# Graph attention in a two-layer decoder: turns by four heads of a graph, mix on four column tiles, and work moved into the drain

### What does this kernel compute?

```python
def gat_layer(x, adj, W, a_self, a_neigh, b):      # 8 heads of 32, 256 nodes
    feat = jnp.einsum('nf,hfo->hno', x, W)
    attn_self = jnp.einsum('hno,ho->hn', feat, a_self)
    attn_neigh = jnp.einsum('hno,ho->hn', feat, a_neigh)
    e = attn_self[:, :, None] + attn_neigh[:, None, :]
    e = jax.nn.leaky_relu(e, LRELU_ALPHA)
    e = e + MASK_VAL * (1.0 - adj)[None, :, :]
    alpha = jax.nn.softmax(e, axis=-1)
    out = jnp.einsum('hnm,hmo->hno', alpha, feat) + b[:, None, :]
    out = jnp.transpose(out, (1, 0, 2)).reshape(out.shape[1], -1)
    return jax.nn.elu(out)
...
x = _layernorm(x + _L0_xattn_ref(ctx_512, x, ...), axis=-1)   # vmap over 4 graphs
x = _layernorm(x + _L0_ffn_ref(x, ...), axis=-1)              # silu(x w1q) * (x w3q) @ w2q
```

### What was edited?

The head order becomes four heads of one graph, then four of the other. `gat_mix` runs once in four turns, on all four groups of 32 columns; `ptb` becomes two buffers of four turns each. The ELU steps follow by fours. Four folding pieces move from steps 54 to 57 to steps 60, 61, 64 and 65. The transposed output of pair 0, its residual, statistics and scaling, and the transposes and splitting of its normalized rows come two steps earlier. The first of the two early ffn chunks is issued at step 68, ahead of the last mix; the second stays behind it. GpSimd's `inverse_std(1, 0)` also moves from step 60 to 58.

```diff
--- before.py
+++ after.py
@@ -66,7 +66,7 @@
 FOLDS = {22: (0, "g", 0, 6), 23: (0, "g", 1, 7), 30: (0, "b", 0, 4), 31: (0, "b", 1, 4), 32: (0, "b", 2, 4),
          33: (0, "b", 3, 4), 35: (0, "c", 0, 5), 36: (0, "c", 1, 5), 38: (0, "c", 2, 6), 39: (0, "c", 3, 6),
          46: (1, "g", 0, 4), 47: (1, "g", 1, 5), 48: (1, "b", 0, 4), 49: (1, "b", 1, 4), 50: (1, "b", 2, 4),
-         51: (1, "b", 3, 4), 54: (1, "c", 0, 7), 55: (1, "c", 1, 7), 56: (1, "c", 2, 6), 57: (1, "c", 3, 6)}
+         51: (1, "b", 3, 4), 60: (1, "c", 0, 7), 61: (1, "c", 1, 7), 64: (1, "c", 2, 0), 65: (1, "c", 3, 0)}
 TERNARY_STEPS = {4: (0, 0), 6: (0, 1), 7: (0, 2), 9: (1, 0), 10: (1, 1), 12: (1, 2), 13: (2, 0), 14: (2, 1), 15: (2, 2)}
 NEG = -1e30
 
@@ -179,7 +179,7 @@
         mask = [carve(A1, 2048 + 1024 * i, TPP, D) for i in range(2)]
         sel_r = carve(RA, 4160, 2 * GH, P, rows=TR)
         nl = carve(A1, 6208, 2, 512)
-        eb, pb, ptb = carve(A1, 7232, 2, 512), carve(A1, 8256, 4, 512), carve(A0, 6144, 4, 512)
+        eb, pb, ptb = carve(A1, 7232, 2, 512), carve(A1, 8256, 4, 512), [carve(A0, a, 4, 512) for a in (0, 6144)]
         g_v, g_m = carve(A1, 11328, 2, D), carve(A1, 11840, 2, D)
         nmax_b, sum_b = carve(A1, 12352, 4, 2), carve(A1, 12360, 4, 2)
         trow = [carve(R1, 512 * i, PT, rows=TR) for i in range(2)]
@@ -204,7 +204,7 @@
         logits, gap, rank, combine = (carve(A1, 10240 + 64 * i, TILES, NE) for i in range(4))
         above, level = (carve(A1, 10496 + 256 * i, TPP * NE, NE).rearrange("p (t e) f -> p t e f", e=NE) for i in range(2))
         top, weight_sum = (carve(A1, 11008 + 8 * i, TILES) for i in range(2))
-        fold_g, fold_b = carve(A0, 0, 2, 512, rows=QCH), carve(A0, 1024, 512)
+        fold_g, fold_b = carve(A0, 2048, 2, 512, rows=QCH), carve(A0, 3072, 512)
         kv_cos, kv_sin = carve(Q0, 0, TILES, CTX), carve(Q0, 512, TILES, CTX)
 
         bank = [ctx.enter_context(nc.psum_tensor(f"bank{i}", [P, 512], F32)) for i in range(8)]
@@ -261,7 +261,7 @@
 
         def head_graph(n):
 
-            return 2 * (n % 16 // 4) + n % 2, n // 2 % 2
+            return 4 * (n % 16 // 8) + n % 4, n // 4 % 2
 
         def moved(by_dve, by_act, n):
             return (by_act if n % 2 else by_dve), n // 2 + 1
@@ -487,18 +487,16 @@
                                          pb[:, n % 4, s * S + mt * P:s * S + (mt + 1) * P])
                 last.then_inc(b_pt, 1)
 
-            def gat_mix(n):
-
-                lp, (h, j) = n // 16, head_graph(n)
-                b_ = 4 + 2 * (h // 4) + j
-                if h % 4 == 0:
-                    claim(b_, (b_m, 4 * lp + 2 * (h // 4) + j + 1))
-                pe.wait_ge(b_ev, n + 2)
+            def gat_mix(f):
+
+                lp, g, j = f // 4, f // 2 % 2, f % 2
+                ps = claim(4 + 2 * g + j, (b_m, f + 1))
+                pe.wait_ge(b_ev, 4 * f + 4)
                 for mt in range(2):
-                    for u in range(2):
-                        q = 32 * (h % 4 + u)
-                        last = pe.matmul(bank[b_][q:q + GO, 0:S], ft[lp % 2][:, 2 * j + mt, (h + u) * GO:(h + u + 1) * GO],
-                                         ptb[:, (n + u) % 4, mt * S:(mt + 1) * S], start=(mt == 0), stop=(mt == 1))
+                    for u in range(4):
+                        h = 4 * g + u
+                        last = pe.matmul(ps[32 * u:32 * u + GO, 0:S], ft[lp % 2][:, 2 * j + mt, h * GO:(h + 1) * GO],
+                                         ptb[f % 2][:, u, mt * S:(mt + 1) * S], start=(mt == 0), stop=(mt == 1))
                 last.then_inc(b_av, 1)
 
             def gat_out(p):
@@ -522,15 +520,17 @@
                         node_features(k // 16 + 1, FEATURE_STEPS[k % 16])
                     if k in FOLDS:
                         fold_queries(*FOLDS[k])
+                    if k == GN + 4:
+                        swiglu_in(0, (0,))
                     if 3 <= k < GN + 3:
                         gat_turn(k - 3)
-                    if 6 <= k < GN + 6 and k % 2 == 0:
-                        gat_mix(k - 6)
-                    if k == 48 + 11:
+                    if k >= 8 and k % 4 == 0:
+                        gat_mix((k - 8) // 4)
+                    if k == 48 + 9:
                         gat_out(0)
-                    if k == GN + 1:
+                    if k == GN - 1:
                         norm_transposes(1, 0, banks=(4, 5))
-                swiglu_in(0, range(2))
+                swiglu_in(0, (1,))
                 gat_out(1)
 
 
@@ -949,7 +949,7 @@
                 act.activation(nl[:, n % 2, :], bank[n % 2][:], ACT.Prelu, scale=0.2, alpha=5.0).then_inc(b_lr, 1)
 
             def stage_b():
-                for k in range(GN + 9):
+                for k in range(GN + 8):
                     if k + 1 < GN:
                         leaky(k + 1)
                     if 1 <= k <= GN:
@@ -962,14 +962,14 @@
                                                   ACT.Exp, bias=nmax_b[:, n % 4, s:s + 1], scale=-1.0,
                                                   accum_out=sum_b[:, n % 4, s:s + 1])
                         last.then_inc(b_exp, 1)
-                    n = k - 8
-                    if 0 <= n < GN and n % 8 in (5, 7):
-                        f = n // 8 * 2 + n // 2 % 2
+                    if k >= 11 and (k - 11) % 4 == 0 and k - 11 < GN:
+                        f = (k - 11) // 4
                         act.wait_ge(b_m, f + 1)
                         act.activation(g_m[:, f % 2, :], g_m[:, f % 2, :], ACT.Exp).then_inc(b_em, 1)
                     if k - 1 in FOLDS:
                         fold_queries(*FOLDS[k - 1])
-                    if k == GN + 2:
+                    if k == GN:
+                        act.wait_ge(b_av, GN // 4 - 1)
                         norm_moves(1, 0, banks=(4, 5))
                     if (k - 1) % 16 in FEATURE_STEPS and 0 <= (k - 1) // 16 < 3:
                         node_features((k - 1) // 16 + 1, FEATURE_STEPS[(k - 1) % 16])
@@ -1335,29 +1335,27 @@
                     n = k - 5
                     if 0 <= n < GN:
                         dve.wait_ge(b_pt, n + 1)
-                        if n >= 4:
-                            dve.wait_ge(b_av, n // 2 - 1)
-                        dve.tensor_copy(ptb[:, n % 4, :], bank[2 + n % 2][:]).then_inc(b_ev, 1)
-                    n = k - 7
-                    if 0 <= n < GN and n % 8 in (5, 7):
-                        lp, g, j = n // 16, n // 8 % 2, n // 2 % 2
-                        f = 4 * lp + 2 * g + j
-                        dve.wait_ge(b_av, n // 2 + 1)
+                        if n >= 8:
+                            dve.wait_ge(b_av, n // 4 - 1)
+                        dve.tensor_copy(ptb[n // 4 % 2][:, n % 4, :], bank[2 + n % 2][:]).then_inc(b_ev, 1)
+                    f = (k - 10) // 4
+                    if k >= 10 and (k - 10) % 4 == 0 and f < GN // 4:
+                        lp, g, j = f // 4, f // 2 % 2, f % 2
+                        dve.wait_ge(b_av, f + 1)
                         if f >= 2:
                             dve.wait_ge(b_h, f - 1)
                         ps = bank[4 + 2 * g + j][:, 0:S]
                         bias = gbias[:, 2 * (lp // 2) + g:2 * (lp // 2) + g + 1]
                         dve.tensor_scalar(g_v[:, j, :], ps, bias, 0.0, ALU.add, ALU.max)
                         dve.tensor_scalar(g_m[:, j, :], ps, bias, 0.0, ALU.add, ALU.min).then_inc(b_m, 1)
-                    n = k - 9
-                    if 0 <= n < GN and n % 8 in (5, 7):
-                        lp, g, j = n // 16, n // 8 % 2, n // 2 % 2
-                        f = 4 * lp + 2 * g + j
+                    f = (k - 12) // 4
+                    if k >= 12 and (k - 12) % 4 == 0 and f < GN // 4:
+                        lp, g, j = f // 4, f // 2 % 2, f % 2
                         dve.wait_ge(b_em, f + 1)
                         dve.wait_ge(b_m, f + 1)
                         dve.scalar_tensor_tensor(ht[lp % 2][:, g, j * S:(j + 1) * S], g_m[:, j, :], -1.0, g_v[:, j, :],
                                                  ALU.add, ALU.add).then_inc(b_h, 1)
-                    if k == GN + 3:
+                    if k == GN + 1:
                         x_rest(0, (4, 5))
                     if k == 2:
                         norm_stats(0, 1)
@@ -1365,9 +1363,9 @@
                         norm_scale(0, 1)
                     if k in TERNARY_STEPS:
                         ternary_weights(*TERNARY_STEPS[k])
-                    if k == 48 + 12:
+                    if k == 48 + 10:
                         norm_stats(1, 0)
-                    if k == 48 + 15:
+                    if k == 48 + 13:
                         norm_scale(1, 0)
 
             def weight_scales():
```

### Where does the old version spend its time?

The page is one execution under the profiler, slowest core; times in us unless marked ns, Lnnn a source line. Parts: engine busy times, 40 slices in busy tenths (PEclk is TensorE's granted clock), DMA queues, the critical chain, the costliest instruction groups (busy, mean ns, idle before and its releaser), DMA issues.

```text
span 735.2 us, 12751 instructions
## 1 busy us (share of the span) xinstructions
PE 645.0 (88%) x4118; PEld 488.0 (66%) x4118; DVE 475.6 (65%) x1478; ACT 395.9 (54%) x1176; POOL 266.7 (36%) x434
## 2 busy tenths in 40 slices
PE   6877789999977988788876779999999999999993
PEld 3455557878755864556654556677767888888882
DVE  2666988786787555878872366646576376554446
ACT  2513768787663335888974346645546264433220
POOL 0033876565552000445652234543344221112101
PEclk9979899999998999999987999999999999999997
DMA  8600034030030004000000000010000101100001
GB/s 227 222 1 0 2 76 141 1 101 2 1 143 1 1 1 172 1 2 1 2 1 1 1 1 1 1 45 0 1 1 1 44 1 44 44 1 1 1 0 57
DMA packets 7541, 24.77 MB, mean 34 GB/s; under 512 B 2125, under 2 KB 3085, under 8 KB 6861
## 3 DMA queue, kind: packets, MB, share of 16 engines
q1 hardware_dynamic: 7477, 23.97, 10.1%
HBM read 22.92 MB, written 1.05 MB: 33 GB/s over the span
## 4 chain that ended last, share of the span: by engine, by line
PE 69%; DVE 16%; ACT 8%; issue 6%; DMA 1%; POOL 1%; DVEq 0%; POOLq 0%; SPq 0%; ACTq 0%
PE bank L847 11%; PE bank L342 10%; PE bank L860 5%; PE bank L372 5%; PE bank L748 5%; PE bank L767 4%; PE bank L791 4%; PE bank L500 3%; PE bank L550 3%; ACT A L1076 3%; PE bank L476 2%; DVE stat L1226 2%; PE bank L393 2%; DVE A L1331 2%; PE bank L620 1%
## 5 line engine op out<-in xcount | busy, mean ns | idle before, releaser
L342 PE MATMUL bank<-ident,A 128*128 128x128 f32 x864 | 124.3, 282 | 23.1 <-POOL A L1715 7.6
L342 PEld LDWEIGHTS bank<-ident,A 128*128 128x128 f32 x864 | 99.9, 145 | 45.8 <-issue 19.9
L1715 POOL TENSOR_SCALAR A<-A 128x256 f32<-128x256 f32 x128 | 83.9, 668 | 62.2 <-DVE A L1322 61.6
L1102 ACT ACTIVATE A<-bank,A 128x256 f32<-128x256 f32 x128 | 59.0, 475 | 55.4 <-DVE A L1537 55.4
L1742 POOL TENSOR_SCALAR A<-A,sum_d 128x128 f32<-128x128 f32 (+1 forms) x128 | 57.8, 472 | 80.7 <-DVE sum_d L1500 80.6
L1742 POOL TENSOR_SCALAR A<-A 128x256 f32<-128x256 f32 x128 | 59.8, 482 | 67.3 <-DVE A L1531 67.1
L1537 DVE TENSOR_REDUCE A<-bank 128x2 f32<-128x512 f32 x64 | 43.1, 680 | 44.7 <-PE bank L767 44.7
L847 PE MATMUL bank<-RF 128*128 128x512 f32 x288 | 67.9, 391 | 0.0
L1692 POOL TENSOR_SCALAR veps<-mean_var 128x4 f32<-128x4 f32 x12 | 3.7, 311 | 171.8 <-DVE mean_var L1229 171.7
L961 ACT ACTIVATE A<-A 128x256 f32<-128x256 f32 x128 | 63.4, 499 | 0.9 <-DVE A L1331 0.9
L949 ACT ACTIVATE A<-bank 128x512 f32<-128x512 f32 x64 | 38.0, 595 | 44.6 <-PE bank L477 37.4
(11 more groups left out here) (170 smaller groups left out, 1410.5 us busy)
## 6 DMA issues: line engine op xcount, KB each, us to landing
MW<-moe_dram SPq DMA_DIRECT2D x8, 768.0 KB, 4.4
MW<-ffn_dram SPq DMA_DIRECT2D x3, 768.0 KB, 18.0
MW<-m_q_dram SPq DMA_DIRECT2D x2, 1024.0 KB, 7.4
MW<-m_o_dram SPq DMA_DIRECT2D x1, 2048.0 KB, 7.9
MW<-m_kcq_dram SPq DMA_DIRECT2D x2, 768.0 KB, 6.9
XT<-x_t_dram SPq DMA_DIRECT2D x2, 512.0 KB, 5.3
X<-x_dram SPq DMA_DIRECT2D x1, 1024.0 KB, 15.2
out_dram<-X SPq DMA_DIRECT2D x2, 512.0 KB, 2.6
```

Of the source, the lines that this page charges most:

```text
L342: return pe.transpose(dst, src, ident[:])
L1102: last = act.activation(pe_[:, n % 6, s * S:(s + 1) * S], bank[n % 3][:, s * S:(s + 1) * S], ACT.Exp, bias=nmax_e[:, n % 6, s:s + 1], accu ...
L1715: last = pool.tensor_scalar(w, w, sum_b[:, n % 4, s:s + 1], 1.0, ALU.mult, ALU.mult)
```

### What were the times without the change?

| | us |
|---|---|
| time, median of 3 runs (lowest to highest) | 736.52 (735.85 to 741.73) |
| the profiled execution: its own time | 737.26 |
| the profiled execution: span | 735.2 |
| TensorE matmul busy | 645.0 (88%) |
| VectorE busy | 475.6 (65%) |
| ScalarE busy | 395.9 (54%) |
| GpSimd busy | 266.7 (36%) |

### What happened to the run time?

New time over old: 0.9841, so faster.

The changed kernel takes 725.13 us (median of 4 runs, 724.35 to 727.42), the kernel before 738.33 us in the runs beside it (735.85 to 741.73). The ratio is 0.9841, 95% interval 0.9813 to 0.9868. Ratios are taken from the fast runs alone, those within 1.5% of the fastest of their kernel. The profiled span is 723.1 us; before it was 735.2.

The account below looks back on a forecast made before the run. TensorE was taken to bound most of the graph attention, VectorE its first turns and the drain. Gains of 7 + 3 + 1.5 = 11.5 us, less 2 us for VectorE's small slack, gave 727 us, range 720 to 734.

Parts of the forecast that it names:

- The cause: In the graph attention's mix, sixteen records on four column tiles should need less than 1.98 us; about 7 us in all.
- The step that sized it: A mix group of sixteen records was taken at 1.2 to 1.3 us, gaining 0.7 to 0.75 us per four heads.
- How many groups count: About 10 of the 16 mix groups lie where TensorE binds, making about 7 us; the others are worth nothing.
- The folding pieces: Four pieces leave turns that TensorE binds for the drain, where it idles; 0.84 us each, about 3 us.
- The ffn chunk: One first ffn chunk moves ahead of the last mix, under VectorE's copies, leaving the last ELU uncovered; 1.5 us net.
- The deduction: 2 us off, as VectorE has only 5.5 us of slack in 30 and must fit the normalization between turns.
- The sum: Mix 7, folding pieces 3 and ffn chunk 1.5 make 11.5 us; less 2 us, this gives 727 us.
- The feared opposite: Four tiles do not stream together, the mix keeps 1.98 us per four heads, the ffn chunk delays later work; 740 us.

### Why was the prediction right, and which of its steps were not?

The forecast was 727 us, 9.5 us less than 736.5; measured were 725.13 us beside 738.33, 0.9841 [0.9813, 0.9868]. The main cause was named rightly and sized too small, one smaller step failed, and the price of another stays open. Below, a turn is the work on one head of one graph, and the ELU of a turn is the first VectorE instruction behind the mix that ends with it.

**The cause.** The mix multiplies the features of each head (32 columns of the array) by its probabilities. With two heads at a time, eight matmul records on two column tiles took 0.99 us; with four heads, sixteen records on four column tiles take 1.00 us. That this comes from the tiles was shown by one kernel with the same sixteen records in one group on two tiles (it leaves half of the heads out of the output): a group takes 1.85 us, turns 16 to 47 took 74.97 us, where they took 75.49 before and 67.68 with the change, and none of the gain in time was left (733.07 to 744.68 us in ten runs, ratio 1.0037 [0.9997, 1.0076]). With the mix alone changed, the stretch from the ELU of turn 7 to the end of the ffn's first half took 155.18 us, with the whole change 155.15, before 165.03: the mix is 9.85 of those 9.88 us.

**The step that sized it.** The prediction took 1.2 to 1.3 us for a group of sixteen, since it let the weight loads and the wait at the group's end grow into it, and so 0.70 to 0.75 us for four heads (1.98 less 1.2 to 1.3 is 0.68 to 0.78). Measured were 1.00 us, so 0.98 us for four heads, and turns 16 to 47, eight groups, took 75.49 us before and 67.68 after, which is the same 0.98. The two-tile kernel splits it. Two groups of eight took 1.98 us, one group of sixteen on the same two tiles 1.85, on four tiles 1.00: 0.13 us is the group saved, 0.85 the two tiles more. Eight records more on two tiles cost 0.86 us, four for each tile, so 0.215 us a record and tile; four of those make 0.86 of the 1.00 us, and 0.14 is what a group costs besides. The prediction read two tiles side by side from a mean record of 406 ns, eight of them in 0.99 us. That reading was too easy, since the length of a record counts no tiles: at full clock it is 385 ns on two tiles and on four, and four records are under way at a time on two. The Trainium skill's page "TensorEngine Tiling (Array Packing)" says under Key Properties that different tiles can load weights and multiply in parallel; the trace agrees, with eight records under way at a time on four tiles where there were four on two.

**How many groups count.** About 10 of 16 were counted, those where TensorE binds, and the others as worth nothing. In turns 16 to 47 all 8 groups counted in full, 7.8 us. The first turns, where VectorE was busy 24.23 of 25 us before, gave 0.9 us up to turn 15's ELU, which is within the spread of the traces. In turns 48 to 63 the mix alone brought 2.3 us (33.40 to 31.13), the worth of two to three of four groups. That makes about 10 groups, as counted; the sum of the mix, 7 us in the prediction and 9.85 in the trace, was short by the price of a group.

**The folding pieces.** They were to give 3 us, as each costs TensorE 0.84 us where it stood and the drain has idle TensorE time. This step failed. With the pieces put back the kernel took 726.54 us instead of 725.13, within the spread, and the stretch to the end of the ffn's first half was 1.4 us shorter, half of it in turns ahead of the edit, and not 3 us longer. In the chain of waits three pieces stand at their old place with 2.52 us, and two at the new one with 2.44 us, of which one takes 1.60 us because the granted clock is at its lower level: the new place was not free. TensorE also idled soon after the old place, busy for 0.46 of 3 us; whether that made the old place cheaper is not shown apart.

**The ffn chunk.** 1.5 us net were forecast, for one chunk under VectorE's last copies. With the chunk put back, the part behind turn 63's ELU took 2.0 us more and the whole stretch 1.6 us more (728.27 us in time). The part alone shows 1.5 to 2.1 us between any trace with the chunk moved and any without; the net figure is from one pair. This term held.

**The deduction.** 2 us were taken off for VectorE's small slack, with the normalization earlier among the turns. With the normalization alone put back, turns 48 to 63 took 31.04 us instead of 33.43, so 2.4 us in one pair of traces, and the time was the same within 0.2 us (725.32). Behind the earlier statistics TensorE is idle for 1.50 us, and the mean granted clock is 0.66 for 10 us. But that does not explain the difference: over these turns it was 0.85 with the whole change and 0.84 with the mix alone, which took 31.13 us. Neither the size of this term nor its cause is settled.

**The sum.** 7 + 3 + 1.5 - 2 came out near the truth by compensation, and that was luck: the mix gave 2.9 us more, and the three moves together 0.03 us in the trace where 2.5 were forecast. In the profiled spans 0.7 us ahead of turn 7's ELU came on top, and 1.5 us behind the ffn's first half, in code that the change does not touch. The feared opposite, four tiles that do not stream together, is excluded by the 1.00 us group.

### What carries over to other kernels?

When a matmul fills only 32 columns and other independent ones are at hand, put all four on their own column groups in one burst: where TensorE sets the pace, four cost what two did. Count the gain by turns in which TensorE binds, and count again after the gain: here three small moves, forecast at 2.5 us from the trace of before, came to 0.03 us together, and the folding pieces moved out of one stretch stood in the chain of another. Small moves beside a large one should be timed apart: one of these three was worth 2 us where it acted, and another may have lost as much.

### What did the runs show of the hardware?

- Sixteen matmul records of 128x32 by 256 columns in f32 take 1.00 us on four column tiles and 1.85 us on two, at full clock; eight on two take 0.99 us. The mean record, 385 ns before and after the change where the granted clock is 1.00, says nothing of this; the busy time of the group does.
- The order within the burst did not matter: with heads 0 and 1 issued complete ahead of heads 2 and 3 the group took 1.01 us, and eight records were under way at once from its second tenth of a microsecond on. The page "TensorE: Matmul & The Clock Gate" of the Trainium skill gives, in its Part 3 on packing small matmuls, a measured speedup of 2.38 times for three column tiles with 512 columns; no run here uses one tile or three. From two tiles to four, with 256 columns, this case shows 1.85 / 1.01 = 1.83 times.
- The same group on four tiles takes 1.86 us where the granted clock is 0.50 (the 1.2 GHz level), as much as on two tiles at full clock. It did so in the changed kernel 4.4 us after a stretch of 1.50 us in which TensorE was idle.
